# Moving half a feed-forward product of block 1 into the tail of a windowed-attention kernel, and the last block's subtraction ahead on GpSimd

**Profile.** How to read it: one execution, slowest core, us unless ns; L and a number is a source line. 1 busy time by engine, 2 the same in 40 slices (tenths; PEclk the granted TensorE clock), 3 DMA queues, 4 the chain that set the end, 5 groups by cost and what they waited for, 6 DMA issues and landing times.

```text
span 204.4 us, 3698 instructions; the slowest of 8 cores (198.9 to 204.4 us)
## 1 busy us (share of the span) xinstructions
PE 165.2 (81%) x1320; PEld 91.6 (45%) x1320; DVE 148.2 (73%) x219; ACT 150.3 (74%) x122; POOL 145.4 (71%) x105
## 2 busy tenths in 40 slices
PE   7929774996869199896899697987699995998891
PEld 7707242422222022351327444531656454896790
DVE  3698899099999959999799269999952677015302
ACT  2369999919895999995989996999999931511020
POOL 6789999299986999999689959997998102001101
PEclk9965899588888856999589999999699999999998
DMA  5899817804799845000001550000167100540000
GB/s 118 208 292 346 218 19 167 128 0 103 153 198 190 184 124 135 3 2 0 3 0 38 147 138 29 0 5 2 25 118 156 40 3 20 132 156 29 0 0 26
DMA packets 16930, 18.66 MB, mean 91 GB/s; under 512 B 1584, under 2 KB 14096, under 8 KB 16912
## 3 DMA queue, kind: packets, MB, share of 16 engines
q1 hardware_dynamic: 16272, 17.85, 37.8%
q10 hardware_dynamic: 640, 0.57, 1.0%
HBM read 12.42 MB, written 5.51 MB: 88 GB/s over the span
## 4 chain that ended last, share of the span: by engine, by line
PE 33%; DVE 23%; issue 20%; DMA 6%; ACT 4%; SPq 3%; POOL 3%; DVEq 1%; POOLq 0%; ACTq 0%
PE lg_ps L946 12%; DVE ring L673 11%; PE sum_ps L1094 4%; DMA now<-features 3%; PE sum_ps L1071 3%; DMA features<-band 3%; DVE lt_ps L665 2%; POOL ring L605 2%; PE turn_ps L1071 2%; DVE now_ps L695 2%; SPq L407 2%; ACT ring L449 2%; PE now_ps L895 2%; PE turn_ps L908 1%; PE sum_ps L1038 1%
## 5 line engine op out<-in xcount | busy, mean ns | idle before, releaser
L605 POOL TENSOR_TENSOR ring<-past,now 128x896 f32<-128x896 f32 (+7 forms) x64 | 125.4, 2010 | 5.2 <-DMA past<-features 3.6
L449 ACT ACTIVATE ring<-ring,posb 128x2048 f32<-128x2048 f32 (+7 forms) x64 | 117.1, 1893 | 1.7 <-POOL ring L605 1.6
L673 DVE TENSOR_TENSOR ring<-past,now_ps 128x1152 f32<-128x1152 f32 (+7 forms) x64 | 80.3, 1275 | 10.0 <-DMA now<-features 4.7
L946 PE MATMUL lg_ps<-ring,small 128*32 128x512 f32 (+14 forms) x512 | 71.3, 666 | 10.5 <-ACT ring L449 6.7
L620 POOL TENSOR_TENSOR rstd<-ve,minus_half 128x1 f32<-128x1 f32 x8 | 4.5, 558 | 44.5 <-DVE ve L780 44.5
L946 PEld LDWEIGHTS lg_ps<-ring,small 128*32 128x32 f32 x512 | 13.5, 120 | 40.6 <-issue 17.8
L472 ACT ACTIVATE th<-lt_ps,half_bias 128x256 f32<-128x256 f32 x16 | 7.5, 466 | 15.5 <-DVE lt_ps L665 15.5
L1094 PE MATMUL sum_ps<-w,hT 128*128 128x256 f32 x48 | 11.4, 384 | 0.3 <-ACT hT L492 0.3
L665 DVE STREAM_TRANSPOSE lt_ps<-lg_ps 128x512 f32<-128x512 f32 x16 | 11.6, 722 | 0.0
L616 POOL TENSOR_TENSOR E_<-logit,mx 128x1024 f32<-128x1024 f32 (+1 forms) x4 | 7.5, 1863 | 4.5 <-DVE mx L723 4.5
L1094 PEld LDWEIGHTS sum_ps<-w,hT 128*128 128x128 f32 x48 | 8.7, 190 | 2.5 <-issue 0.8
(11 more groups left out here) (156 smaller groups left out, 218.2 us busy)
## 6 DMA issues: line engine op xcount, KB each, us to landing
band<-band_scratch SPq DMA_DIRECT2D x16, 256.0 KB, 4.0
band_scratch<-E_ SPq DMA_DIRECT2D x4, 512.0 KB, 11.5
past<-features SPq DMA_DIRECT2D x4, 512.0 KB, 11.1
band_scratch<-E_ SPq DMA_DIRECT2D x28, 64.0 KB, 3.0
w<-w1T SPq DMA_DIRECT2D x1, 1024.0 KB, 8.5
w<-w2T SPq DMA_DIRECT2D x1, 1024.0 KB, 12.3
past<-features SPq DMA_DIRECT2D x4, 256.0 KB, 6.2
now<-features SPq DMA_DIRECT2D x4, 224.0 KB, 11.6
```

The source lines that it names most:

```text
L449: nc.scalar.activation(v, v, ACT.Gelu, bias=posb[:, u:u + 1]).then_inc(gelu_done, 1)
L605: nc.gpsimd.tensor_tensor(to, before, at, ALU.subtract).then_inc(diff_pool, 1)
L673: nc.vector.tensor_tensor(to, before, at, ALU.subtract).then_inc(diff_dve, 1)
L946: ins = nc.tensor.matmul(lg_ps[r % 2][32 * hg:32 * hg + 32, :].rearrange("p (h t) -> p h t", h=HPG)[:, :, lo:P], wlog[:, s, :], ring[:, g ...
```

**Starting point.**

| what | before |
|---|---|
| time, median of 3 | 204.32 us (204.12 to 205.39) |
| time of the profiled execution | 206.09 us |
| its span, slowest core (core 2) | 204.4 us |
| spans of the eight cores | 198.9 to 204.4 us |
| busy, share of the span: TensorE / VectorE / ScalarE / GpSimd | 81% / 73% / 74% / 71% |
| TensorE busy in 160 to 165, 165 to 170, 170 to 175 us | 5.00, 4.11, 2.76 us |
| TensorE busy in 175 to 180, 180 to 185 us | 4.97, 5.00 us |
| a layer norm in the tail, from its statistics (189.34) to the end of the normalised row (191.38) | 2.04 us |
| granted TensorE clock in all of these stretches | 1.00 |
| last load of a band in the tail issued, first turn of a band that it feeds | 178.2, 182.35 us |

**Reference program.**

```python
disp_win = jnp.pad(disp, pad)[:, :, idx, :]                # 64 tokens up to this one
strain = disp_win - disp[:, :, :, None, :]
fused = strain @ strain_fused_w.T + strain_fused_b
bond_feats, damage_feats = (fused[..., :BD], fused[..., BD:])
bond_logits = (gelu(bond_feats + pos_feat) @ bond_out_w.T)[..., 0]
damage = jax.nn.sigmoid((gelu(damage_feats) @ damage_out_w.T)[..., 0] + damage_out_b)
logits = jnp.where(cmask, bond_logits - damage * 10.0, -jnp.inf)
weights = jax.nn.softmax(logits, axis=-1)
out = jnp.einsum('bhtw,bhtwd->bhtd', weights, val_win)     # then @ c_proj_w.T
...
x = _layernorm(x + attn(x)); x = _layernorm(x + ffn(x))    # ffn: 256 -> 1024 -> 256, ternary weights
```

**Change tried.** In block 1 (the second entry of each table) the second half of the second feed-forward product goes from step 59 to step 66, and that block's second layer norm and result from steps 59 to 61 to steps 79 and 80, behind the first norm of block 2. `NORM_ORDER` is the new order of the norms, and the waits count by it. Block 2's weighing, projection and first hidden half, which had `sum_ps`, get the three banks of `now_ps`. In the last block GpSimd subtracts the maximum at step 71 and no longer at step 84; the reciprocal root of block 2's first norm, at step 74, now follows it.

```diff
@@ -34,6 +34,7 @@
 RUN = W * HPG
 ROW = NH * BAND
 HALVED = TB - 2
+NORM_ORDER = (0, 1, 2, 4, 3, 5, 6, 7)
 FC = FF // P
 MASKED = -1e30
 
@@ -50,7 +51,7 @@
 
 EARLY_MAX_AT = 0
 MAX_AT = (5, 6, 6, 7)
-SUB_AT = (4, 6, 5, 20)
+SUB_AT = (4, 6, 5, 7)
 EXP_AT = (7, 9, 8, 8)
 BAND_AT = ((12, 11, 11), (13, 12, 13), (14, 14, 14), (15, 15, 14))
 COPY_AT = ((13, 13, 14), (14, 14, 14), (15, 15, 15), (16, 16, 17))
@@ -72,10 +73,10 @@
 HIDDEN_AT = ((25, 23, 30, 32), (25, 23, 30, 33), (26, 23, 30, 38), (26, 24, 31, 38))
 GELU_AT = ((26, 25, 28, 26), (27, 27, 28, 40))
 FEED_BIAS_AT = (26, 25, 31, 26)
-FEED_AT = ((26, 26, 35, 39), (26, 27, 37, 39))
-FEED_STATS_AT = (27, 28, 37, 34)
-FEED_RSTD_AT = (27, 28, 37, 34)
-RESULT_AT = (29, 29, 46, 40)
+FEED_AT = ((26, 26, 35, 39), (26, 34, 37, 39))
+FEED_STATS_AT = (27, 47, 37, 34)
+FEED_RSTD_AT = (27, 47, 37, 34)
+RESULT_AT = (29, 48, 46, 40)
 LAST = 40
 GELU_SET_AT = 14
 FILL_AT = {28: 8}
@@ -290,7 +291,9 @@
 
         def weigh_bank(b):
 
-            return lt_ps if b == TB - 1 else sum_ps
+            if b == TB - 2:
+                return now_bank(0)
+            return (lt_ps if b == TB - 1 else sum_ps)[:]
 
         def disp_bank(b):
             return turn_ps if b == 0 else sum_ps
@@ -299,6 +302,8 @@
             return lg_ps[0][:] if b == TB - 1 else turn_ps[:]
 
         def project_bank(b):
+            if b == TB - 2:
+                return now_bank(1)
             return lg_ps[1][:] if b == TB - 1 else sum_ps[:]
 
         def tokens_bank(b):
@@ -307,12 +312,18 @@
         def hidden_bank(b, n):
             if b == TB - 1:
                 return now_ps[:, HPG * n:HPG * (n + 1), :].rearrange("p h t -> p (h t)")
+            if b == TB - 2 and n == 0:
+                return now_bank(2)
             return (sum_ps, turn_ps)[n][:]
 
         def feed_bank(b):
             if b == TB - 1:
                 return now_ps[:, 2 * HPG:3 * HPG, :].rearrange("p h t -> p (h t)")
             return sum_ps[:]
+
+        def normalised(k):
+
+            return NORM_ORDER.index(k) + 1
 
         def past_ready(eng):
 
@@ -391,7 +402,7 @@
                              scratch[b % 2, :, hg * ROW // HG:(hg + 1) * ROW // HG]).then_inc(band_in[hg], 16)
 
             def store(b):
-                sp.wait_ge(norm_done, 2 * b + 2)
+                sp.wait_ge(norm_done, normalised(2 * b + 1))
                 sp.dma_start(out[b * P:(b + 1) * P, :], xt[:, b, :]).then_inc(stored, 16)
 
 
@@ -616,7 +627,7 @@
                 nc.gpsimd.tensor_tensor(weights(q), logit[:, q, :, :], maxima(b, q), ALU.subtract).then_inc(sub_done, 1)
 
             def rstd_of(k):
-                pool.wait_ge(ve_done, k + 1)
+                pool.wait_ge(ve_done, normalised(k))
                 nc.gpsimd.tensor_tensor(rstd[:, k:k + 1], ve[:, k:k + 1], minus_half[:], ALU.pow).then_inc(rstd_done, 1)
 
             for g in range(LEAD):
@@ -774,13 +785,13 @@
                 else:
                     dve.wait_ge(cp_full, b + 1)
                 nc.vector.bn_stats(stats[:, k, :], row).then_inc(stat_done, 1)
-                dve.wait_ge(stat_done, k + 1)
+                dve.wait_ge(stat_done, normalised(k))
                 nc.vector.bn_aggr(mv[:, k, :], stats[:, k, :]).then_inc(aggr_done, 1)
-                dve.wait_ge(aggr_done, k + 1)
+                dve.wait_ge(aggr_done, normalised(k))
                 nc.vector.tensor_scalar(ve[:, k:k + 1], mv[:, k, 1:2], EPS, None, ALU.add).then_inc(ve_done, 1)
 
             def normalise(k):
-                dve.wait_ge(rstd_done, k + 1)
+                dve.wait_ge(rstd_done, normalised(k))
                 row = (feed_bank if k % 2 else project_bank)(k // 2)[:, 0:C]
                 nc.vector.tensor_scalar(xt[:, k // 2, :], row, mv[:, k, 0:1], rstd[:, k:k + 1], ALU.subtract, ALU.mult).then_inc(norm_done, 1)
 
@@ -974,6 +985,9 @@
                 pe.wait_ge(band_in[n], 16 * TB)
                 pe.wait_ge(pt_evac, HG * (TB - 1))
                 pe.wait_ge(lt_full, ALL // GRP)
+                pe.wait_ge(o_norm, TB - 1)
+                pe.wait_ge(norm_done, normalised(2 * TB - 4))
+                pe.wait_ge(h_gelu, 2 * TB - 3)
                 for h in range(HPG):
                     ins = nc.tensor.transpose(band_bank(TB - 1, n)[:, h * P:(h + 1) * P], band[:, n, :, h], ident[:])
                 ins.then_inc(pt_full, 1)
@@ -1007,8 +1021,9 @@
                 pe.wait_ge(pt_evac, HG * b + n + 1)
                 if n == 0:
                     values_ready(b)
-                    pe.wait_ge(*sum_read[-1])
-                    sum_read.append((o_norm, b + 1))
+                    if b < TB - 2:
+                        pe.wait_ge(*sum_read[-1])
+                        sum_read.append((o_norm, b + 1))
                 weigh_group(b, n, pt_sb[:, n % 2, :, :])
 
             def turn_attention(b):
@@ -1025,9 +1040,11 @@
             def project_residual(b):
                 if b == TB - 1:
                     pe.wait_ge(lt_full, ALL // GRP)
+                elif b == TB - 2:
+                    pe.wait_ge(pt_evac, HG * b + 2)
                 else:
                     pe.wait_ge(*sum_read[-1])
-                    sum_read.append((norm_done, 2 * b + 1))
+                    sum_read.append((norm_done, normalised(2 * b)))
                 for c in range(CC):
                     nc.tensor.matmul(project_bank(b)[:, c * P:(c + 1) * P], xp[:, c, W + b * P:W + (b + 1) * P], ident[:],
                                      start=(c == 0), stop=False)
@@ -1039,7 +1056,7 @@
                 ins.then_inc(cp_full, 1)
 
             def turn_tokens(b):
-                pe.wait_ge(norm_done, 2 * b + 1)
+                pe.wait_ge(norm_done, normalised(2 * b))
                 if b == TB - 1:
                     pe.wait_ge(pt_act, HG // 2)
                 else:
@@ -1053,6 +1070,8 @@
                 if b == TB - 1:
                     pe.wait_ge(pt_evac, HG * TB - HG // 2)
                     pe.wait_ge(pt_act, HG // 2)
+                elif b == TB - 2 and n == 0:
+                    pe.wait_ge(pt_evac, HG * b + 3)
                 else:
                     bank_read = (sum_read, turn_read)[n]
                     pe.wait_ge(*bank_read[-1])
@@ -1079,7 +1098,7 @@
                     pe.wait_ge(pt_act, HG // 2)
                 else:
                     pe.wait_ge(*sum_read[-1])
-                    sum_read.append((norm_done, 2 * b + 2))
+                    sum_read.append((norm_done, normalised(2 * b + 1)))
                 nc.tensor.matmul(feed_bank(b)[:, 0:C], ones_bf[:], bias_parts[:, P:P + C], start=True, stop=False)
 
             def feed_out(b, n):
```

**Predicted.** TensorE was taken to set the pace where the change acts. About 1.9 us gained, less some 0.6 us of waiting for the last bands, left about 1.3 us: 203.0 us, range 202.1 to 204.3 us.

**Outcome.** The kernel now needs 1.7% more time.

| what | before | after |
|---|---|---|
| time, median of 7 | 205.58 us (204.12 to 206.34) | 210.1 us (207.08 to 211.74) |
| ratio to before, 95% interval | 1 | 1.0167 (1.0121 to 1.0213) |
| time of the profiled execution | 206.09 us | 209.62 us |
| its spans, eight cores | 198.9 to 204.4 us | 201.6 to 207.9 us |

The kernel became slower by 1.2 to 2.1%; 203.0 us was forecast. The median after also holds disturbed executions, which the ratio leaves out.

A forecast was written before the change was run, and what follows sets the result against it.

The forecast's parts named there:

- The store holds the queue: SyncE's queue: block 1's result store, ahead of the last weights' first half, moves band loads from 176.41 to about 177.2 us.
- TensorE waits some 0.6 us: Before the turns of the last bands: TensorE ready at 180.4 us, bands from 181.1, a wait of some 0.6 us.
- Everything from 159 us on comes about 1.9 us earlier: Through block 2's feed-forward: eight products of 1.99 us move into TensorE's wait, so the feed-forward ends at 180.4 us.
- The strongest way to the other side: the queue is held longer, TensorE idles, 205.2 us: Before the last block: last band lands only at 184.5 us, TensorE idles, 205.2 us; chance of slower by over 1% 0.05.

**Why the prediction was wrong.**

The main cause of the slowdown is the held SyncE queue. The store of block 1's result was made to wait for a norm that now comes behind the copy of block 2's tokens, and in that queue it stands ahead of the scratch stores of the last block's weights. So the loads of the last bands go out late, TensorE waits for them, and its clock falls. With the store put behind the last band loads, and nothing else changed, the kernel took 0.9951 of before (0.9927 to 0.9974) in place of 1.0167; with the moved product put back and the store left ahead of the loads, it stayed slower, at 1.0196 (1.0157 to 1.0236).

Point by point:

- "The store holds the queue": right, and nearly its place. Forecast were loads of the last bands at 177.2 us on core 2, 14.2 us after its last gelu (the copy and norm sum to 174.4 there, where 174.6 was written); core 1, whose clock stayed full, had 14.0. The median of the cores was 15.3, since on most of them block 2's projection and the moved product ran at the low clock and delayed the norm that the store waits for.
- "TensorE waits some 0.6 us" for the last bands, before it turns (transposes) them: this is the step that failed. It priced one wait, that for the first band, and both of its terms came from the slowest core, core 2. There the loads had gone out 13.5 us after the last gelu and took 3.9 us to land; the eight cores' medians were 12.1 and 4.7 us. So the loads moved by 3.2 us in the median (12.1 to 15.3) where 0.8 was forecast. From the first load's issue to TensorE's arrival at the turns there had been 5.8 us of room; 3.2 us were left, for loads that take about 5 us. The turns behind the first then waited again for their bands. In the median of the cores 1.25 us were lost before the first turn and 1.77 us from the first to the last, 3.02 us together; on core 1, at the full clock throughout, the turns took 1.61 us more than before.
- "Everything from 159 us on comes about 1.9 us earlier", as eight products of 1.99 us leave the full stretch: too much by 0.8 us already at the last logits. It was read from the slowest core, core 2, whose clock had been down at 144 to 148 us (0.59) and whose logits were behind. The timeline of core 2 in the kernel before shows its last gelus ending at 162.96 and the last logits at 167.05, 4.09 us later:

```profile
155.29 7.67 ACT L449 ACTIVATE ring<-ring,posb 128x2048 f32<-128x2048 f32 x4
...
165.13 1.92 PE L946 MATMUL lg_ps<-ring,small 128*32 128x512 f32 x16
```

  On core 3 the last gelus end at 160.70 and the logits at 163.22, 2.52 us later, and six more cores are like it (2.52 to 2.54):

```profile
154.91 5.79 ACT L449 ACTIVATE ring<-ring,posb 128x2048 f32<-128x2048 f32 x3
...
161.30 1.92 PE L946 MATMUL lg_ps<-ring,small 128*32 128x512 f32 x16
```

  After the change 1.39 us was left, a gain of 1.14 us, as the logits cannot end before the last gelu. And the moved product cost 1.61 us behind the logits: on core 1 about 0.5, as its 1.89 us nearly filled the old gap of 1.94, and on the cores with a fallen clock about 1.7, where the product took 2.4 us and block 2's projection 1.6 to 1.9 in place of 1.1. So up to the end of block 2's feed-forward the move lost 0.5 us in the median of the cores and gained 0.7 on core 1, where 1.9 us of gain were forecast.
- "The granted clock" was in no term of the sum. Behind the broken-up turns it fell to 1.2 GHz on six of eight cores, and the same work from the turns up to block 3's first norm took 1.2 us more. With idle products in the waits the clock stayed full on all cores until 185 us, on six of them through the rest of this stretch, and these 1.2 us were gone in the median, while the loads of the bands went out as late as without them (one profiled execution of each).
- "The strongest way to the other side: the queue is held longer, TensorE idles, 205.2 us": the right mechanism, with a chance of 0.05 for slower by over 1%, and priced at 0.4% over before where 1.2 to 2.1% were measured. In the medians of the cores the terms come to 4.7 us: 1.14 won up to the last logits, 1.61 lost up to the end of block 2's feed-forward, 3.02 around the turns, 1.21 behind them. The time of the two profiled executions differs by 3.5 us, for it is that of the slowest core, and core 2 of before was no typical one: its last gelu came 2.0 us later than the median of its cores, and its last logits another 1.6.

**What to carry to other kernels.**

When a result is made later, look at who issues its store, and at what stands behind that store in the same queue: an issuing queue that works in order turns a wait off the critical path into one on it. A store that nobody needs soon belongs behind the loads that somebody waits for. The Trainium skill, "DMA: Bandwidth & Descriptors", section "Issuing engines are not separate DMA queues", says that issuing on several engines saves only the issuing engine's time. The transfers agree with it: with the two halves of the last block's softmax weights issued less than 1 us apart from SyncE and ScalarE they took 3.1 and 3.4 us to land (medians of eight cores, kernel with the store put behind); 2.3 us apart, in the kernel before, they took 2.1 and 2.2. But the issuing engine's time, with its waits, was what counted here.

Before a gain is read from the slowest core's trace, it should be compared with the other cores at the same two marks: what a clock dip had put on core 2 was no gain to be had on the seven others.

**What the runs showed of the hardware.**

Work that is moved into a gap of TensorE can take longer there than where it came from: in the four kernels with the product in the tail, 22 of 32 cores had a granted clock below 0.9 somewhere in 164 to 173 us, where block 2's projection and the product run (2.43 us for the eight products in place of 1.89); with the product at its old place it was none of 16 before 170 us, and 4 of 16 in 170 to 176. On the slowest core of the changed kernel TensorE was busy for 0.52 us of 163 to 164 us and 0.29 of 164 to 165, and the clock fell at 166. Core 3 of the kernel before was busy for all of the first of these microseconds and 0.27 of the second, and kept the full clock. That the gaps ahead of the product are what lowers the clock was not tested.

The kernel with the store put behind was 0.5% faster than before, although its stages behind the last gelu sum to 0.5 us more in the median. Its cores lay closer together (200.2 to 201.6 us, before 198.9 to 204.4), and the time is that of the slowest. The late last logits (4.1 us behind the last gelu) were seen on 2 of the 16 cores with the product at its old place, each after a clock dip at 140 to 148 us, and on none of the 32 with it in the tail. That this is where the 0.5% comes from is likely, but rests on one profiled execution of each kernel.
